# Last block's norms, gate and output projection in halves; block 0's mu_x mix on VectorE

**Profile.** One profiled execution on the slowest core, in us unless ns is written; L12 is line 12 of the kernel. 1 busy time (PEld: TensorE's weight loads), 2 busy tenths in 40 slices (PEclk: granted clock), 3 DMA queues, 4 the chain that ended last, 5 costly groups with the idle time before them and its releaser, 6 DMA issues.

```text
span 1650.1 us, 28458 instructions
## 1 busy us (share of the span) xinstructions
PE 1595.5 (97%) x9762; PEld 1244.4 (75%) x9762; DVE 1502.5 (91%) x2359; ACT 1059.5 (64%) x2121; POOL 1358.2 (82%) x722
## 2 busy tenths in 40 slices
PE   5879999999999999999999999999999999999977
PEld 5757777877777787777778777777877777887756
DVE  5489999999999999999999999999999999999991
ACT  3347666776766677666667676666767666676543
POOL 4578888988888898888889888888988888898751
PEclk8989999999999999999999999999999999999999
DMA  8344565554456555445545544555544465554440
GB/s 272 72 79 78 114 133 119 114 115 100 102 116 133 115 118 109 99 102 124 132 112 123 102 100 105 127 126 111 128 97 99 106 131 121 113 125 100 86 86 26
DMA packets 169453, 184.51 MB, mean 112 GB/s; under 512 B 19424, under 2 KB 154208, under 8 KB 169184
## 3 DMA queue, kind: packets, MB, share of 16 engines
q1 hardware_dynamic: 155488, 144.95, 43.5%
q0 software_dynamic: 5120, 20.98, 4.7%
q10 hardware_dynamic: 8704, 16.78, 2.8%
HBM read 29.53 MB, written 16.78 MB: 28 GB/s over the span
## 4 chain that ended last, share of the span: by engine, by line
PE 83%; POOL 5%; ACT 3%; DMA 3%; DVE 3%; SPq 2%; issue 2%; POOLq 0%; DVEq 0%; ACTq 0%
PE W L893 32%; PE W L1068 14%; PE W L1083 7%; PE O L1050 7%; PE R L893 5%; PE W L971 4%; PE W L987 4%; PE W L900 3%; POOL kv L424 2%; SPq L353 2%; DMA vB<-vT 2%; PE W L1092 2%; PE W L1038 1%; PE W L1030 1%; DMA wv_s<-in_wv 1%
## 5 line engine op out<-in xcount | busy, mean ns | idle before, releaser
L835 DVE TENSOR_TENSOR_SCAN state<-DK,state,kv 128x256 f32<-128x256 f32 x1024 | 688.7, 729 | 21.7 <-POOL kv L424 20.0
L424 POOL TENSOR_TENSOR kv<-vB,kT 128x1024 f32<-128x1024 f32 x256 | 604.6, 2369 | 25.8 <-DMA vB<-vT 18.0
L413 POOL TENSOR_TENSOR mx<-mx,xT 128x1024 f32<-128x1024 f32 x160 | 350.6, 2191 | 153.4 <-DVE mx L807 153.0
L845 DVE TENSOR_TENSOR state<-state,R 128x1024 f32<-128x1024 f32 x256 | 303.7, 1207 | 21.5 <-PE R L893 20.5
L1068 PE MATMUL W<-wo_s,yT 128*128 128x512 f32 x512 | 233.4, 599 | 0.7 <-POOL yT L446 0.7
L893 PE MATMUL W<-mx,wg_s 128*128 128x256 f32 x1024 | 231.6, 379 | 0.0
L893 PE MATMUL W<-mx,wv_s 128*128 128x256 f32 x1024 | 226.3, 379 | 0.1
L807 DVE TENSOR_TENSOR mx<-W,delta 128x512 f32<-128x512 f32 x320 | 209.6, 680 | 14.9 <-PE W L971 14.9
L893 PEld LDWEIGHTS W<-mx,wg_s 128*128 128x128 f32 x1024 | 194.7, 190 | 26.5
L893 PEld LDWEIGHTS W<-mx,wv_s 128*128 128x128 f32 x1024 | 192.2, 190 | 25.1 <-issue 0.3
L1068 PEld LDWEIGHTS W<-wo_s,yT 128*128 128x128 f32 x512 | 95.5, 196 | 99.3 <-issue 98.4
(11 more groups left out here) (115 smaller groups left out, 2955.4 us busy)
## 6 DMA issues: line engine op xcount, KB each, us to landing
vB<-vT SPq DMA_DIRECT2D x1024, 128.0 KB, 3.3
out_h<-h ACTq DMA_DIRECT2D x32, 512.0 KB, 5.1
zs<-zs SPq DMA_DIRECT2D x32, 64.0 KB, 1.9
state<-in_wx SPq DMA_DIRECT2D x1, 1280.0 KB, 7.9
h<-in_tok,idx_u POOLq DMA_INDIRECT x64, 5.8
wv_s<-in_wv SPq DMA_DIRECT2D x1, 1024.0 KB, 16.2
state<-in_w_ffn_t SPq DMA_DIRECT2D x1, 1024.0 KB, 18.7
state<-in_w_ffn SPq DMA_DIRECT2D x1, 1024.0 KB, 21.0
```

The costliest lines, as they stand in the source:

```text
L413: nc.gpsimd.tensor_tensor(m, m, xT[:, n.off % 2, :, 1:TB + 1], ALU.add).then_inc(p_add, 1)
L424: nc.gpsimd.tensor_tensor(kv[:, at:at + 2, :, :], vB[:, slot:slot + 2, :, :], kT[:, j.off % 2:j.off % 2 + 1, :, :].to_broadcast([P, 2, HH, ...
L835: ins = nc.vector.tensor_tensor_scan(state[:, v, hh, 1:TB + 1], d_t[:, hh, :], kv[:, v % KVRING, hh, :], state[:, v, hh, 0:1], ALU.mult, A ...
L845: nc.vector.tensor_tensor(s, s, R[:, :].rearrange("p (m a t) -> p m a t", m=1, a=HH).to_broadcast([P, 2, HH, TB]), ALU.mult)\
```

**Starting point.**

| what | value |
|---|---|
| median time of 3 runs | 1652.31 us (1651.59 to 1653.04) |
| the profiled execution's own time | 1652.09 us |
| its span | 1650.1 us |
| granted TensorE clock, mean | 0.988 |
| TensorE busy | 1595.5 us, 97% |
| VectorE busy | 1502.5 us, 91% |
| GpSimd busy | 1358.2 us, 82% |
| ScalarE busy | 1059.5 us, 64% |
| last store is issued | 1646.59 us |

**Reference program.**

```python
h = W[x] + A[x] @ B                                   # (8, 1024, 512)
# attention on xn = layernorm(h)
delta = shift(xn) - xn
z   = tanh((xn + delta * mu_x) @ Wx1)                 # the mu_x mix: what moves to VectorE in block 0
mus = einsum(z, Wx2)                                  # five mixes of xn and delta
r, w, k, v, g = projections of xn + delta * mus
S = 0
for each token:                                       # per head: 8 x 16 state, 32 heads
    o = r @ (S + bonus * k v);  S = S * exp(-exp(w)) + k v
on = (o - mean) * rsqrt(var(o) + 1e-5) * gn_w + gn_b  # over the 16 values of each head
h = h + (on * g * sigmoid(g)) @ Wo
# feed-forward
h = h + layernorm(h) @ binarize(weight).T + bias
```

**Modification.** In the last block, the squares of the attention output are taken in two halves, and their sum over the four tiles is done by four accumulated matmuls in place of two GpSimd adds and one matmul. The normalisation (VectorE), the scale (ScalarE) and the gate (VectorE in place of GpSimd) go by halves, and the output projection starts on the first half for both rows. The second layer norm takes the statistics of each row when that row is there, and a Ln of one element is put ahead of them. The store goes out as two transfers. The `keep_clock` counts there become 22 and 20, from 30 and 28. In block 0, the mu_x mix is four VectorE instructions, ahead of the centring of the value weight, in place of four ScalarE instructions and a GpSimd add.

```diff
             def add_squares(t, _):
+                if last(t):
+                    return
...
             def gated(t, _):
+                if last(t):
+                    return
...
+            def last_deviation(t):
+
+                q, at = t.off % 4, t.off % 2
+                nc.scalar.activation(lnv[:, 1, 1 - at, 0:1], eps_s[:, 0:1], ACT.Ln).then_inc(c_ln, 1)
+                act.wait_ge(c_ln, 2)
+                for c in range(TC):
+                    emptied(act, t, f"wo{c}")
+                    nc.scalar.activation(nmean[:, 1, at, c:c + 1], total[:, 1, at, c:c + 1], ACT.Copy, scale=-1.0 / D).then_inc(c_ln, 1)
+                    act.wait_ge(c_ln, 3 + c)
+                    ins = nc.scalar.activation(xn[:, c, :], h[:, q, c, HALF:HALF + D], ACT.Square, bias=nmean[:, 1, at, c:c + 1],
+                                               accum_out=ssq[:, 1, at, c:c + 1])
+                ins.then_inc(a_st2, 2)
...
             def squares(t, _):
 
-                wait(act, v_ob, t.times(2, 2))
                 if t.off > 0:
                     filled(act, t + -1, "wo1")
+                if last(t):
+                    for i in range(2):
+                        act.wait_ge(v_ob, t.times(2, i + 1))
+                        nc.scalar.activation(sq[:, 2 * i:2 * i + 2, :], ob[:, t.off % 2, 2 * i:2 * i + 2, :], ACT.Square).then_inc(a_sq, 1)
+                    return
+                wait(act, v_ob, t.times(2, 2))
...
             def scaled(t, _):
 
-                emptied(act, t, "var")
+                if not last(t):
+                    emptied(act, t, "var")
                 for m in range(VT):
+                    if last(t) and m == 0:
+                        act.wait_ge(v_on, 1)
+                    if last(t) and m == VT // 2:
+                        emptied(act, t, "var")
...
             def store(t, _):
+                if last(t):
+                    for c in range(TC):
+                        emptied(act, t, f"fT{c}")
+                        act.dma_start(out[t.off, :, c * D:c * D + D], h[:, t.off % 4, c, HALF:HALF + D]).then_inc(stored[t.off % 4], 16)
+                    return
...
+            def first_mix0():
+
+                dve.wait_ge(p_delta, 1)
+                for f in range(KD):
+                    ins = nc.vector.scalar_tensor_tensor(mx[:, 0, f, :], delta[:, f, :], vec_s[:, NC_MU + f:NC_MU + f + 1],
+                                                         xT[:, 0, f, 1:TB + 1], ALU.mult, ALU.add)
+                ins.then_inc(v_mx0, 1)
...
                 if first(n) and c == TC - 1:
                     low_shift_weight()
+                    first_mix0()
                     centre_value_weight()
...
+            def normalise_halves(t):
+
+                at = t.off % 2
+                halves = [slice(2 * i, 2 * i + 2) for i in range(2)]
+                for i, s in enumerate(halves):
+                    nc.vector.tensor_tensor(ob[:, at, s, :], ob[:, at, s, :],
+                                            W[BANK["var"]][:, 0:TB].rearrange("p (m t) -> p m t", m=1).to_broadcast([P, 2, TB]), ALU.mult)\
+                        .then_inc(free[BANK["var"]] if i else v_on, 1)
+                emptied(dve, t, "pg1")
+                for i, s in enumerate(halves):
+                    dve.wait_ge(a_y, t.times(1, i + 1))
+                    nc.vector.tensor_tensor(yT[:, s, :], yT[:, s, :], gate[:, at, s, :], ALU.mult).then_inc(v_y, 1)
...
             def turn_y(t, i):
                 if t.off == NBLK - 1 and i == 0:
-                    keep_clock(30)
+                    keep_clock(22)
...
             def token_shift_rank(n, _):
                 if n.off < 2:
                     keep_clock((20, 14)[n.off])
-                pe.wait_ge(p_mx0, n.times(1, 1))
+                if first(n):
+                    pe.wait_ge(v_mx0, 1)
+                else:
+                    pe.wait_ge(p_mx0, n.times(1))
...
             def variance(t, _):
+                w, f = fill(t, "var")
+                if last(t):
+                    for m in range(VT):
+                        if m % 2 == 0:
+                            pe.wait_ge(a_sq, t.times(1, m // 2 + 1))
+                        ins = nc.tensor.matmul(w[:, 0:TB], head_mean[:, :, :].rearrange("p v h -> p (v h)"), sq[:, m, :],
+                                               start=(m == 0), stop=(m == VT - 1))
+                    ins.then_inc(f, 1)
+                    return
...
+            def proj_o_halves(t):
+
+                keep_clock(20)
+                banks = [fill(t, f"wo{c}") for c in range(TC)]
+                for i in range(2):
+                    pe.wait_ge(v_y, i + 1)
+                    for c, (w, f) in enumerate(banks):
+                        for m in (2 * i, 2 * i + 1):
+                            ins = nc.tensor.matmul(w[:, :], yT[:, m, c:TB:TC], wo_s[:, m, :], start=(m == 0), stop=(m == VT - 1))
+                        if i == 1:
+                            ins.then_inc(f, 1)
+
             def proj_o(t, c):
-                if t.off == NBLK - 1 and c == 0:
-                    keep_clock(28)
+                if last(t):
+                    if c == 0:
+                        proj_o_halves(t)
+                    return
```

More of the change, by code:

```diff
@@ L300, in tower_kernel @@
         p_y = sem("o_gated")
+        v_mx0 = sem("first_mix0_done")
+        v_on = sem("last_o_normalised")
+        v_y = sem("last_o_gated")
         a_st2 = sem("norm2_steps")
@@ L313, in first, with last @@
             return b.off == 0
+        def last(b):
+            return b.off == NBLK - 1
         def filled(eng, b, name):
@@ L405, in mix0_add @@
             def mix0_add(n, _):
-                pool.wait_ge(a_mx0, n.times(1, 1))
+                if first(n):
+                    return
+                pool.wait_ge(a_mx0, n.times(1))
                 nc.gpsimd.tensor_tensor(mx[:, 0, :, :], mx[:, 0, :, :], xT[:, n.off % 2, :, 1:TB + 1], ALU.add).then_inc(p_mx0, 1)
@@ L551, in stats2 @@
                     filled(act, t + X_TURNED_BEFORE, "xT1")
+                if last(t):
+                    last_deviation(t)
+                    return
                 for c in range(TC):
@@ L560, in mix0_scale @@
             def mix0_scale(n, _):
-                if n.off > 0:
-                    filled(act, n + -1, "pv1")
+                if first(n):
+                    return
+                filled(act, n + -1, "pv1")
                 act.wait_ge(p_delta, n.times(1, 1))
@@ L659, in scaled @@
             def scaled(t, _):
-                emptied(act, t, "var")
+                if not last(t):
+                    emptied(act, t, "var")
                 for m in range(VT):
+                    if last(t) and m == 0:
+                        act.wait_ge(v_on, 1)
+                    if last(t) and m == VT // 2:
+                        emptied(act, t, "var")
                     ins = nc.scalar.activation(yT[:, m, :], ob[:, t.off % 2, m, :], ACT.Identity,
                                                bias=gn_half[:, VT + m:VT + m + 1], scale=gn_half[:, m:m + 1])
+                    if last(t) and m == 1:
+                        ins.then_inc(a_y, 1)
                 ins.then_inc(a_y, 1)
@@ L693, in _ @@
             for q in range(4):
-                act.wait_ge(stored[q], 16 * (NBLK // 4))
+                act.wait_ge(stored[q], 16 * (NBLK // 4 + (1 if q == (NBLK - 1) % 4 else 0)))
         @block.vector
@@ L864, in sum_o @@
                 nc.vector.tensor_tensor(o, o, O[i][:, :].rearrange("p (m t) -> p m t", m=2), ALU.add).then_inc(v_ob, 1)
+            def normalise_halves(t):
[9 more added lines that the diff above has]
+                    nc.vector.tensor_tensor(yT[:, s, :], yT[:, s, :], gate[:, at, s, :], ALU.mult).then_inc(v_y, 1)
             def normalise(t, _):
                 dve.wait_ge(a_rg, t.times(2, 2))
+                if last(t):
+                    normalise_halves(t)
+                    return
                 o = ob[:, t.off % 2, :, :]
@@ L1055, in variance @@
             def variance(t, _):
+                w, f = fill(t, "var")
+                if last(t):
+                    for m in range(VT):
[4 more added lines that the diff above has]
+                    ins.then_inc(f, 1)
+                    return
                 pe.wait_ge(p_sq, t.times(2, 2))
-                w, f = fill(t, "var")
                 nc.tensor.matmul(w[:, 0:TB], head_mean[:, :, :].rearrange("p v h -> p (v h)"), sq[:, 0, :], start=True, stop=True).then_inc(f, 1)
+            def proj_o_halves(t):
[8 more added lines that the diff above has]
+                            ins.then_inc(f, 1)
             def proj_o(t, c):
-                if t.off == NBLK - 1 and c == 0:
-                    keep_clock(28)
+                if last(t):
+                    if c == 0:
+                        proj_o_halves(t)
+                    return
                 pe.wait_ge(p_y, t.times(1, 1))
```

**Outcome.** About level: a run takes 0.41% less time than it did.

| | before | after |
|---|---|---|
| median time | 1652.35 us (6 runs, 1651.59 to 1653.33) | 1645.71 us (6 runs, 1644.63 to 1647.62) |
| ratio, 95% interval | | 0.9959 (0.9946 to 0.9972) |
| the profiled execution's own time | 1652.09 us | 1645.95 us |
| its span | 1650.1 us | 1644.2 us |
| granted TensorE clock, mean | 0.988 | 0.989 |

The change saves 6.6 us, 0.4%. The busy times hardly move: what was shortened is a chain in which each engine waits for another.

What follows compares the result with a forecast made beforehand. Behind the last block every stage waits for the one before, so time taken from that chain comes off the total: 1.5 + 3.3 + 2.0 + 0.5 + 0.5 = 7.8 us, from 1652.3 to 1644.5 us, range 1641.8 to 1648.0 us.

Steps and rivals of the forecast that it cites:

- Gate and projection: Behind the last block: normalise, scale and VectorE gate by halves, first half ready some 2.5 us after the reciprocal root; 3.3 us saved.
- Statistics of the second norm: Second norm: early Ln takes the 1.28 us table load off the path, row 0's squares under row 1's matmuls; 2.0 us.
- Variance: Before the output projection: four accumulated matmuls need no GpSimd add, the Ln is held only by its table load; 1.5 us.
- Store: At the kernel's end: splitting the store gives perhaps 0.5 us.
- Block 0's mix: Block 0: the earlier mix alone buys nothing, but GpSimd's add no longer lies over the centring's reduction; 0.5 us allowed.
- The clock, the main doubt: At the output projection: fewer fillers and a longer gap may run part at the lower clock, giving 2 or 3 us back.
- the slow case: Clock falls before the projection and stays down: another 7.1 us there, about 4 us in the last feed-forward; slower, chance 0.02.

**Why the prediction was right, and where its terms were off.**

The change makes the kernel 6.6 us faster (1652.35 to 1645.71 us), and the cause is the chain behind the last block. There no other block's work fills the gaps, so every stage that is taken out or overlapped comes off the end. From the last head-output add to the end of the span, the trace has 41.63 us before and 34.43 us after, 7.2 us less. With block 0's mix put back and only the last block changed, the kernel took 1645.55 us and that stretch 34.40 us: the whole gain lies there. The forecast was 1644.5 us, by a sum of 7.8 us.

- **Gate and projection: 3.3 us forecast, 3.05 us by the traces.** From the Ln of the variance to the first projection matmul, 7.97 us became 4.92 us. With normalisation, scale, gate and projection whole again and the gate on GpSimd, the stretch was 7.97 us again and the kernel took 1648.98 us. With all whole but the gate on VectorE it was 6.87 us. So 1.10 us come from the engine (the gate over all four tiles took 1.23 us on VectorE, 2.34 us on GpSimd) and 1.95 us from halving, where the first projection matmul follows half of the scale and half of the gate. The mechanism was right; the size was 0.25 us off, since "some 2.5 us" from the reciprocal root to the first half was 2.64 us (1615.87 to 1618.51), and the first matmul followed 0.15 us later, at 1618.66.
- **Statistics of the second norm: 2.0 us forecast, 2.01 us by the traces.** From the projection's end to the norm's Ln, 3.92 us became 1.91 us; with the old statistics put back it was 3.92 us and the time 1647.57 us. 1.28 us of it is a table load that now runs while the projection does, 0.73 us is row 0's Square under row 1's matmuls.
- **Variance: 1.5 us forecast, 1.26 us by the traces.** The forecast was that without the GpSimd adds the matmuls start while "TensorE has hardly stood still", and that "the Ln is then held only by its table load". That step was 0.20 us off. The load ends 3.77 us behind the start of the last head-output add, as before (3.76 us), but the Ln starts at 3.97 us: TensorE stood still for 1.05 us, because the PSUM bank that the variance matmuls write was held by the residual add of the block before, and the matmuls then took 1.99 us and ended 0.16 us behind the load. Of the 1.05 us no more than 0.20 us reached the Ln, because its table load is held by that same add: ScalarE issues the store of the block before ahead of it, and stood still for 1.14 us. With the old variance put back this stretch was 5.35 us and the kernel took 1647.47 us. Part of the gain is the clock: the old matmul took 1.22 us at a granted clock of 0.50 in the kernel before, but 0.70 us at 1.00 in a kernel that changed block 0's mix alone, where the stretch was 4.70 us. Beside that trace the new variance saves 0.73 us.
- **Store: 0.5 us forecast, 0.86 us by the traces.** From the last residual adds to the end, 4.83 us became 3.97 us: the first transfer is issued under the second add, and each half lands 2.1 us after its issue, where the whole took 3.1 us. No kernel put the whole store back alone; but in the two traces with a whole store this stretch is 4.83 and 4.89 us, in the six with two transfers 3.88 to 3.97 us.
- **Block 0's mix: 0.5 us was allowed, nothing was found.** That the mix by itself buys nothing was right: VectorE's next step stands behind the centring, which begins when its weight lands. What failed is "GpSimd's add lies over that reduction and no longer would", taken as a cost. The add covers only the first 0.91 us of the reduction in the kernel before, and the reduction took 3.60 us without the add beside it and 3.65 to 3.67 us with it; with block 0's mix as the only change the kernel took 1652.43 us beside 1652.77 us before. The Trainium skill's page "SBUF — State Buffer", section "Who interferes with whom", says that a reduction on VectorE never contends with GpSimd on trn2; the trace agrees, by those 3.60 and 3.65 us. That would have taken the term out.
- **The clock, the main doubt, held at the projection.** The fear was a longer gap than 0.68 us behind fewer filler matmuls. TensorE stood still for 0.49 us, and the projection took 7.11 us at a granted clock of 1.00, as before (7.14 us): 20 fillers were enough, and neither 2 to 3 us nor the 7.1 us of the slow case were given back.

The traced terms that came out, 1.26 + 3.05 + 2.04 + 0.86 us (the third from the projection's start, which adds 0.03 us), make 7.2 us; the times differ by 6.6 us, with an interval of 0.9946 to 0.9972 (8.9 to 4.6 us), which holds both. That the forecast sum, 7.8 us, came so near is in part luck: the variance, the gate and the mix were put 0.24, 0.25 and 0.5 us too high, and the store 0.36 us too low. Nothing shows that the change costs anything elsewhere: with the last block alone changed, the difference in time was 7.2 us (1652.77 to 1645.55).

**What to carry to other kernels.**

In a stretch like the one behind the last block here, where no other work fills the gaps, busy shares say nothing of a change (TensorE's and VectorE's moved by 3 us, in opposite directions); half-sized pieces that feed the next engine early, a faster engine for one stage and a table load issued while another engine works are each worth what the chain shows. Price such a change stage by stage from the timeline, and for every stage that is to start earlier look up what else it waits for: the buffer it writes (here a PSUM bank, 1.05 us of wait, of which 0.20 us delayed the next stage) and the filler work queued ahead of it. Where a step waits for a transfer, as the centring in block 0, making the work ahead of it faster was worth nothing that could be measured.

**What the runs showed of the hardware that was not expected.**

**The same gap does not always cost the clock.** In all eight traces TensorE stands still for 2.60 or 2.61 us near 1580 us, before the last block's first head sums, in code that no kernel here changes. What came behind it differed. The first 16 head-sum records and the 16 records of the next-to-last block's projection took 1.08 and 7.14 us in the kernel before and 1.07 and 7.14 us with the old variance, but 1.67 and 8.18 us in the changed kernel, and up to 1.94 and 8.80 us in the others. The windows of the changed kernel there (stretch, length, busy us and count of TensorE, weight loads, VectorE, ScalarE, GpSimd; granted clock, DMA share, GB/s):

```profile
1580.00:1585.00 5.00, 2.61 (x17) 1.12 (x18) 5.00 (x7) 0.38 (x1) 4.54 (x2) 0.77 0.70 137
...
1585.00:1590.00 5.00, 5.00 (x12) 2.37 (x11) 2.97 (x6) 0.00 (x0) 2.48 (x2) 0.89 0.56 106
```

The kernel before has, in the same stretches:

```profile
1580.00:1585.00 5.00, 2.49 (x20) 1.29 (x21) 4.99 (x7) 0.56 (x2) 4.37 (x2) 1.00 0.71 143
...
1585.00:1590.00 5.00, 5.00 (x13) 2.27 (x12) 4.60 (x9) 0.00 (x0) 2.67 (x2) 1.00 0.59 97
```

The granted clock, third number from the end, is 0.77 and 0.89 (1.00 is 2.4 GHz, 0.5 is 1.2 GHz) where the kernel before has 1.00. These are the 1.30 us by which the last head-output add came later in the changed kernel's trace (0.59 and 1.04 us more in the two groups, less 0.1 us by which it was ahead, and some 0.2 us regained). Six of eight traces lost the clock there, among them the kernel with block 0's mix alone, whose end is the old one; so it is not the new end that does it. The old variance matmul, too, took 1.22 us behind 3.07 us of idleness in the kernel before and 0.70 us behind the same 3.07 us with block 0's mix alone:

```profile
1614.18 0.70 PE L1074 MATMUL W<-yT,head_mean 128*128 128x256 f32 x2 [3.07 <-POOL yT L444]
```

What decides it was not tested; differences of this size may be part of the scatter of 3 to 5 us between runs of one kernel.

**VectorE held by GpSimd.** A VectorE instruction with two SBUF inputs (the last one on the shift weight, 128 x 512) took 2.38 us when it was issued at 21.50 us, just behind the start of GpSimd's subtraction at 21.40 us, which ran to 23.34:

```profile
21.40 1.94 POOL L410 TENSOR_TENSOR delta<-xT 128x1024 f32<-128x1024 f32 x1
```

It took 0.74 us with block 0's mix undone, when it was issued at 21.32 us and the subtraction started at 21.77 us. The same section of the Trainium skill's page "SBUF — State Buffer" says that such an instruction and a GpSimd instruction that reads SBUF lock each other out, and that the order of issue decides who waits; the trace agrees, by the 2.38 and 0.74 us.
